# Attention loop: exponential scores 34 slots behind the maxima instead of 26, and a new order of the row stores, loads and reordered copies

## The diff under test

Two lags, a new order of stores and loads, later reordered copies.

LAGX goes from 26 to 34 and LAGV from 31 to 39. Before, the stores of the four kinds stood at slots 29, 41, 35, 46 (kinds 0, 1, 2, 3) and their loads at 33, 43, 38, 49, each load 2 to 4 slots behind its store. Now the stores stand at 29, 38, 47, 58 and the loads at 40, 46, 57 and, for kind 3, at slot 8 of the next batch. GpSimd splits the keys at slots 30 to 35 right behind the queries, and the reordered copies come after both, at 40 to 44 and 47 to 54. Work that hangs on the exponentials (the values, their transposes, the projection, the sum into x) moves 8 to 12 slots later, and the transpose of the gates moves from slot 47 to slot 39. The loop has 12 more slots at its end. The amount of work of each kind is the same. The diff, without the plain renumbering of slots on the engines:

```diff
@@ -35,9 +35,10 @@
 WIN = 64
+STORED, LOADED = (29, 38, 47, 58), (40, 46, 57)
 UNITS = TILES * NU
-LAGX = 26
-LAGV = 31
+LAGX = 34
+LAGV = 39
 NX = NE0 + 2
@@ -476,7 +477,7 @@
             def store_rows(K, kind):
-                sp.wait_ge(split_step, 14 * K + (4, 11, 7, 14)[kind])
+                sp.wait_ge(split_step, 14 * K + (4, 8, 11, 14)[kind])
                 of = (parts, parts2)[kind // 2][:, kind % 2]
@@ -512,11 +513,12 @@
                 if 0 <= k + 1 < B:
-                    for kind, stored, loaded in ((0, 29, 33), (2, 35, 38), (1, 41, 43), (3, 46, 49)):
-                        if l == stored:
-                            store_rows(k + 1, kind)
-                        if l == loaded:
-                            load_rows(k + 1, kind)
+                    if l in STORED:
+                        store_rows(k + 1, STORED.index(l))
+                    if l in LOADED:
+                        load_rows(k + 1, LOADED.index(l))
+                if 0 <= k < B and l == 8:
+                    load_rows(k, 3)
                 if 0 <= k < B:
@@ -655,7 +657,7 @@
             def split(K, side, step):
-                n = 14 * K + 7 * side + step
+                n = 14 * K + 4 * side + step
                 f, (h, m, lo) = qs[side], (parts[:, side, part, :] for part in ((0, 1, 2), (2, 1, 0))[side])
@@ -673,7 +675,7 @@
             def reorder(K, side, part):
-                pool.wait_ge(split_step, 14 * K + 7 * side + 4)
+                pool.wait_ge(split_step, 14 * K + 4 * side + 4)
                 if K and part == 0:
@@ -719,14 +721,14 @@
                             gated_input(k, e)
-                if now and l == 14:
+                if now and l == 22:
                     pool.wait_ge(ms_emptied, filled("v", k))
...
                         values(TPB * k + c)
-                if now and l == 29:
+                if now and l == 37:
                     values(TPB * k + TPB - 1)
-                if l % NU == 13 and 0 <= t - 1 < TILES:
-                    u = t - 1
+                if l % NU == 5 and 0 <= t - 2 < TILES:
+                    u = t - 2
                     pool.wait_ge(ot_step, 2 * u + 2)
@@ -751,12 +753,12 @@
                     split(k + 1, 0, (24, 25, 26, 27).index(l))
-                if nxt and l in (29, 30, 31):
-                    reorder(k + 1, 0, l - 29)
-                if nxt and l in (34, 35, 37, 39):
-                    split(k + 1, 1, (34, 35, 37, 39).index(l))
-                if nxt and l in (42, 43, 44):
-                    reorder(k + 1, 1, l - 42)
+                if nxt and l in (30, 31, 32, 35):
+                    split(k + 1, 1, (30, 31, 32, 35).index(l))
+                if nxt and l in (40, 42, 44):
+                    reorder(k + 1, 0, (40, 42, 44).index(l))
+                if nxt and l in (47, 51, 54):
+                    reorder(k + 1, 1, (47, 51, 54).index(l))
                 if G == -WIN + 50:
@@ -1592,8 +1594,8 @@
                                       ALU.max, negate=True).then_inc(mx_done, 1)
-                t = TPB * k + l // NU - 2
-                if l % NU == 12 and 0 <= t < TILES:
+                t = TPB * k + l // NU - 3
+                if l % NU == 4 and 0 <= t < TILES:
                     dve.wait_ge(av_psum, NC * t + NC)
...
```

More of the change, by code:

```diff
@@ L385, in build @@
         rstd_ready = sem("rstd_ready")
-        SLOTS = range(-WIN, WIN * B + 48)
+        SLOTS = range(-WIN, WIN * B + 60)
         MS_ORDER = {}
@@ L392, in build @@
             for what, at, n in (("xT", 7, k + 1), ("v", V_AT[-1], k), ("lg", 15, k + 1), ("q", 23, k + 1), ("k", 27, k + 1),
-                                ("vT", 31, k - 1), ("so", 39, k - 1), ("back", 43, k - 1), ("gT", 47, k + 1)):
+                                ("gT", 39, k + 1), ("vT", 43, k - 1), ("so", 47, k - 1), ("back", 55, k - 1)):
                 if l == at and 0 <= n < B:
                     MS_ORDER[what, n] = len(MS_ORDER)
-            if G in (55, 59):
-                MS_ORDER["taps", (G - 55) // 4] = len(MS_ORDER)
+            if G in (59, 63):
+                MS_ORDER["taps", (G - 59) // 4] = len(MS_ORDER)
             if l % NU == 3 and 0 <= TPB * k + l // NU - 1 < TILES:
@@ L988, in _ @@
                                   stop=True).then_inc(ms_filled, 1)
-                if was and l == 31:
+                if nxt and l == 39:
+                    pe.wait_ge(ms_emptied, filled("gT", k + 1) - 1)
+                    pe.wait_ge(g18_ready, k + 2)
+                    for c in range(TPB):
+                        mm = pe.transpose(MS[0:NE0 + 2, P * c:P * c + P], g18[:, c, :], ident[:, :])
+                    mm.then_inc(ms_filled, 1)
+                if was and l == 43:
                     pe.wait_ge(ms_emptied, filled("vT", k - 1) - 1)
@@ L995, in _ @@
                     mm.then_inc(ms_filled, 1)
-                if was and l == 39:
+                if was and l == 47:
                     pe.wait_ge(ms_emptied, filled("so", k - 1) - 1)
@@ L999, in _ @@
                     pe.matmul(MS[:, :], w_o[:, :], valsT[:, :], start=True, stop=True).then_inc(ms_filled, 1)
-                if was and l == 43:
+                if was and l == 55:
                     pe.wait_ge(ms_emptied, filled("so", k - 1))
@@ L1004, in _ @@
                     mm.then_inc(ms_filled, 1)
-                if G == 55:
+                if G == 59:
                     pe.wait_ge(pool1, N_POOL1)
@@ L1011, in _ @@
                     mm.then_inc(ms_filled, 1)
-                if G == 59:
+                if G == 63:
                     pe.wait_ge(ms_emptied, filled("taps", 1) - 1)
                     pe.matmul(MS[:, 0:INNER], valid[:, 2, :], bias_rows[:, :], start=True, stop=True).then_inc(ms_filled, 1)
[L1015 to L1020, removed]
             XN, LG_PS = (MA, AV), (MB, FF)
@@ L1324, in _ @@
                         act.wait_ge(ms_filled, filled(what, k + 1))
-                        wait(act, split_step, 14 * k + (4, 11)[side])
+                        wait(act, split_step, 14 * k + (4, 8)[side])
                         to, of = qs[side][:, :], MS[:, :]
@@ L1336, in _ @@
                     act.activation(a128[:, :], nea_pair[:, :], ACT.Exp, scale=float(P)).then_inc(a128_ready, 1)
-                if was and l == 32:
+                if was and l == 44:
                     emptied("vT", k - 1, valsT[:, :], MS[:, :])
-                if nxt and l == 48:
+                if nxt and l == 40:
                     if k >= 1:
@@ L1342, in _ @@
                     emptied("gT", k + 1, gT[(k + 1) % 2][0:NE0 + 2, :], MS[0:NE0 + 2, :])
-                if nxt and l == 49:
+                if nxt and l == 41:
                     act.wait_ge(ms_emptied, filled("gT", k + 1))
@@ L1650, in _ @@
                     dve.scalar_tensor_tensor(sg[:, :], th[:, :], 1.0, fA[:, :], ALU.add, ALU.mult).then_inc(sg_ready, 1)
-                if was and l == 40:
+                if was and l == 48:
                     dve.wait_ge(ms_filled, filled("so", k - 1))
@@ L1654, in _ @@
                     dve.scalar_tensor_tensor(zT[:, :], MS[:, :], b_o[:, 0:1], sg[:, :], ALU.add, ALU.mult).then_inc(ms_emptied, 1)
-                if was and l == 44:
+                if was and l == 56:
                     dve.wait_ge(ms_filled, filled("back", k - 1))
@@ L1659, in _ @@
                                       x_all[:, rows, :], ALU.add).then_inc(ms_emptied, 1)
-                if was and l == 45:
+                if was and l == 57:
                     dve.wait_ge(ms_emptied, filled("back", k - 1))
```

## The computation

```python
x = L0_attn_x                                   # (8, 512, 128)
xn = _layernorm(x)
qkv = (xn @ Wqkv.T + bqkv).reshape(B, 16, S, 24)
q, k, v = jnp.split(qkv, 3, axis=-1)
attn = jax.nn.softmax(jnp.einsum('bhsd,bhtd->bhst', q, k) / math.sqrt(8), axis=-1)
s = jnp.einsum('bhst,bhtd->bhsd', attn, v).reshape(B, S, 128) @ Wo.T + bo
g = _silu(_L0_ffn_ref(xn, ...))                 # softmax gate, top 2 of 16 experts, 2 shared
x = x + s * g
...                                             # second layer
```

## Baseline

| what | value |
|---|---|
| median time (3 runs, 1202.54 to 1212.23) | 1204.4 us |
| profiled execution: own time, span | 1202.77 us, 1200.6 us |
| busy PE, DVE, ACT, POOL | 71%, 58%, 46%, 45% |
| one DMA queue (q1) of SyncE, share of 16 engines | 34.0% |
| attention loop, by the 40 slices | about slices 2 to 26 |

### Profiler output for the unedited kernel

How to read it: one execution, slowest core, us unless ns; L and a number is a source line. 1 busy time by engine, 2 the same in 40 slices (tenths; PEclk the granted TensorE clock), 3 DMA queues, 4 the chain that set the end, 5 groups by cost and what they waited for, 6 DMA issues and landing times.

```text
span 1200.6 us, 18356 instructions
## 1 busy us (share of the span) xinstructions
PE 847.7 (71%) x6570; PEld 419.3 (35%) x6570; DVE 690.9 (58%) x1263; ACT 548.1 (46%) x1067; POOL 538.9 (45%) x621
## 2 busy tenths in 40 slices
PE   0177697597597597597597599849348755889891
PEld 0032232132132132132132133128235434677781
DVE  5735465475475475475475476244988965344337
ACT  1203454364364364454454365534236553566552
POOL 1737248248149149149149053016734686112232
PEclk9999789789799798798798699656778986799996
DMA  6565816716625626626626621010000058788432
GB/s 177 131 159 150 177 63 150 160 64 149 160 76 144 153 74 144 156 78 142 165 66 148 160 64 41 6 10 1 0 1 1 0 140 205 196 242 268 135 88 70
DMA packets 125676, 135.44 MB, mean 113 GB/s; under 512 B 23177, under 2 KB 111138, under 8 KB 123938
## 3 DMA queue, kind: packets, MB, share of 16 engines
q1 hardware_dynamic: 114082, 96.45, 34.0%
q10 hardware_dynamic: 9472, 33.82, 8.8%
q0 software_dynamic: 2048, 4.21, 1.0%
HBM read 97.79 MB, written 36.27 MB: 112 GB/s over the span
## 4 chain that ended last, share of the span: by engine, by line
PE 33%; DMA 25%; DVE 15%; POOL 9%; issue 9%; SPq 6%; ACT 2%; DVEq 0%; ACTq 0%; POOLq 0%
DMA qk_scratch<-parts 13%; DMA QT<-nmT 7%; PE AV L933 6%; PE MX L898 6%; DMA Tt<-k_scratch 4%; DVE nmax L1593 3%; PE FF L923 3%; POOL xs_scratch L845 3%; SPq L512 2%; SPq L482 2%; DVE U L1826 2%; PE MX L1182 2%; POOL xg L710 1%; PE MX L1081 1%; PE EX L909 1%
## 5 line engine op out<-in xcount | busy, mean ns | idle before, releaser
L1593 DVE TENSOR_REDUCE nmax<-MX 128x1 f32<-128x512 f32 x512 | 336.0, 684 | 299.9 <-PE MX L898 297.9
L1307 ACT ACTIVATE E<-EX 128x512 f32<-128x512 f32 x512 | 290.4, 597 | 327.9 <-PE EX L909 310.0
L909 PE MATMUL EX<-QT,KT 51*128 51x512 bf16 x512 | 204.7, 453 | 115.1 <-DMA QT<-nmT 111.2
L898 PE MATMUL MX<-KT,QT 48*128 48x512 bf16 x512 | 203.5, 444 | 57.5 <-DMA KT<-qk_scratch 25.3
L710 POOL TENSOR_TENSOR xg<-xg,xnT 128x512 f32<-128x512 f32 x128 | 164.6, 1295 | 13.8 <-DMA xg<-gate_scratch 13.8
L933 PE MATMUL AV<-E,vp 128*32 128x512 f32 x1024 | 160.1, 702 | 0.7 <-ACT E L1307 0.7
L923 PE MATMUL FF<-xg,w_r 64*128 64x512 f32 x256 | 141.2, 632 | 4.1 <-POOL xg L710 4.1
L924 PE MATMUL MA<-xg,w_r 64*128 64x512 f32 x256 | 142.3, 638 | 0.0
L898 PEld LDWEIGHTS MX<-KT,QT 48*128 48x128 bf16 x512 | 63.9, 146 | 220.3 <-DVE nmax L1593 141.5
L733 POOL TENSOR_TENSOR vals<-OT,rden 128x128 f32<-128x128 f32 x32 | 13.0, 406 | 284.1 <-DVE rden L1601 284.1
L909 PEld LDWEIGHTS EX<-QT,KT 51*128 51x128 bf16 x512 | 62.3, 146 | 144.1 <-DMA QT<-nmT 116.7
(11 more groups left out here) (285 smaller groups left out, 1436.2 us busy)
## 6 DMA issues: line engine op xcount, KB each, us to landing
xg<-gate_scratch ACTq DMA_DIRECT2D x64, 512.0 KB, 4.1
Tt<-k_scratch SPq DMA_DIRECT2D x16, 1024.0 KB, 8.2
qk_scratch<-parts SPq DMA_DIRECT2D x32, 384.0 KB, 7.9
QT<-qk_scratch SPq DMA_DIRECT2D x16, 768.0 KB, 7.8
KT<-qk_scratch SPq DMA_DIRECT2D x16, 768.0 KB, 8.1
qk_scratch<-parts SPq DMA_DIRECT2D x32, 256.0 KB, 8.0
eab<-ea_scratch SPq DMA_DIRECT2D x16, 512.0 KB
qk_scratch<-parts SPq DMA_DIRECT2D x32, 128.0 KB, 8.1
```

Of the source, the lines that this page charges most:

```text
L898: pe.matmul(MX[n % 2][:, :], fixed(QT, 0, NROW, t, h, c), moving(KT, 0, NROW, t, h), start=True, stop=True).then_inc(mx_psum, 1)
L909: pe.matmul(EX[n % 2][:, :], fixed(KT, HALF, AROW, t, h, c), moving(QT, HALF, AROW, t, h), start=True, stop=True).then_inc(ex_psum, 1)
L1307: act.activation(E[:, a % 2, h, :], EX[n % 2][:, :], ACT.Exp, scale=float(HD) ** -0.5).then_inc(e_ready, 1)
L1593: dve.tensor_reduce(nmax[t % 2][:, :, :].rearrange("p h c -> p (h c)")[:, u:u + 1], MX[G % 2][:, :], AX.X, ALU.max, negate=True).then_inc( ...
```

## Timing with the edit

Faster: a run takes 11.0% less time than it did.

The changed kernel takes 1073.0 us (median of 4 runs, 1070.1 to 1074.75) against 1204.1 us; the ratio is 0.890, 95% interval [0.885, 0.894]. The profiled execution took 1070.1 us, its span is 1067.9 us, where the one of before took 1202.77 us with a span of 1200.6 us.

The account below looks back on a forecast made before the run. PE in the attention loop was taken as bound less by its own work than by arrival of the copies of the split maxima. 1204.4 - 110 - 30 - 9 + 6 + 10 = 1071, plus 9 unforeseen: 1080 us, range 1060 to 1112.

Parts of the forecast that it names:

- The main cause: Attention loop: SyncE sat until a store landed before issuing its load; copies of the maxima behind such round trips left late.
- The waits: Attention loop: nearly all of PE's 110.5 us of waits for DMA QT<-nmT, about 16 us per batch, expected to go.
- The slow clock: Behind each wait in the loop: some 3.5 us from 13 us at clock 0.73, about 30 us in all saved.
- The gap: SyncE's stores and loads: 8 to 11 slots, 8.5 to 11.7 us, against a 9.2 us round trip; SyncE hardly blocks.
- The start: Before the first KT rows, where PE waited 25.3 us: one of three round trips falls away, 9 us saved.
- The end: End of the loop: eight more slots of exponentials alone, an estimated 6 us added.
- New waits: In the loop: GpSimd, both splits close together, makes PE wait one or two us a batch for split maxima, 10 us.
- The sum: Whole kernel: 1204.4 - 110 - 30 - 9 + 6 + 10 = 1071 us, before the allowance for unforeseen waits.
- the 9 us added for waits not foreseen: Whole kernel: allowance of 9 us on top of 1071, giving the predicted 1080 us.
- The terms of the loop: Attention loop: 110 us of waits for copies and 30 us of slow clock saved, 10 us of GpSimd waits added.

## Afterwards

### Why the prediction held, and which of its steps did not

The main cause. In the kernel before, the small copies of the split maxima, which TensorE (PE) needs for its exponentials, stood in SyncE's program behind store and load round trips of about 9 us each, packed into slots 29 to 49. The copies that left at 315.77 us left 27.8 us after those before them, where 16 slots take 17 us:

```profile
287.98 3.01 SPq L512 DMA_DIRECT2D QT<-nmT  x4
```

PE waited 111 us in all for such copies. Moving only SyncE's stores and loads to their new slots, with lags and GpSimd as before, took that wait to 6.7 us and the time from 1205.7 to 1118.6 us. With the rest of the new order as well (GpSimd's splits and reordered copies, the earlier transpose of the gates, the later values) it is 1081.3 us, and with the longer lag, the whole change, 1073.0 us. So of the 131 us some 87 belong to SyncE's slots, 37 to the rest of the new order and 8 to the lag, taken in this order. With SyncE's slots and GpSimd's order left as before, the longer lag and the moves of gates and values that stay with it give 52 to 54 us (1152.1 us).

The waits. The prediction had nearly all of 110 us go; no wait of PE for the copies is left in the changed kernel. It named the reason, that SyncE sat for its stores while the copies stood behind. With the copies moved to ScalarE's queue in the kernel before, PE's wait for them was 4.0 us at the old lag and with the same bulk, so neither the amount of bulk nor the lag by itself made them late. That run took 1207 us all the same, since each of the four issues takes 0.74 us on ScalarE, and PE then waited 67.8 us for exponentials. The Trainium skill, page "DMA: Bandwidth & Descriptors", section "Issuing engines are not separate DMA queues", says that issuing from several engines only saves the sequencer's time for the issue, usually small beside the transfer. In this kernel it did more, as the copies no longer stood behind what SyncE had to do first, and the issue time was not small: 3.1 us per tile, some 99 us over the 32 tiles, ahead of work that PE waits for.

The slow clock. The prediction put 30 us on the lower granted clock behind each wait. PE's 6570 matmuls ran 32.1 us shorter in total, and a batch of the loop shows a granted clock of 1.00 (2.4 GHz) where it showed 0.87. The Trainium skill, page "TensorE: Matmul & The Clock Gate", section "What's actually happening", says that the throttled clock is the default and that activity releases it; in the loop the trace agrees, 0.73 in the 13 us behind an 11 us wait before, 1.00 throughout a batch without such waits. Behind the loop it was not so simple (last section), and not all of the 32.1 us are the loop's. From the first copies to the last batch's copies PE's busy time fell by 27.7 us, a part of it because the longer lag moves 24 matmuls out of this stretch; the start and the end gave 4.5 and 4.3 us, and the second layer took 4.4 more. So the size is about right for the loop, and the match with the total is partly chance.

The gap. The prediction said that 8 to 11 slots between a store and its load (14 for the fourth pair, which it left out) help because SyncE then hardly blocks. That step was too narrow. With loads 4 slots behind the stores SyncE blocked 151 us for its stores, as before the change, and the kernel took 1074.2 us. Blocking is harmless where the copies behind it have room; with short gaps and the old lag of 26 the kernel took 1132.3 us, with 48.5 us of waits for the copies. What gains is that the round trips are spread over a batch in place of slots 29 to 49, and then either the gap or the lag.

The start. Predicted -9 us for one round trip less. The wait before the first maxima did fall by 9.0 us (25.3 to 16.3), and they started at 58.2 us in place of about 68 us. But PE then waited 9.4 us for the first gated inputs: the matmuls on them began at 72.8 us, where they had begun at 72.5 us, since the store of the gates, which these inputs hang on, left hardly earlier (59.2 against 60.0 us). By the first copies only 4.6 us were left.

The end. Predicted +6 us for eight more slots of exponentials; the stretch from the last batch's copies to the last sum into x came out 3.5 us shorter (78.9 against 82.4 us). The granted clock goes with the difference, 0.91 over this stretch where it was 0.76. At clocks near that of before the predicted cost is there: four kernels with the lag of 26 took 79.8 to 82.4 us at 0.76 to 0.77, two with the lag of 34 and other slots for the stores or loads 85.4 us at 0.79 and 88.9 us at 0.74. What the prediction did not have is the faster clock at the end, and no run shows what brought it.

New waits. Predicted 10 us, for GpSimd's split of the maxima. That wait fell, 6.2 to 4.8 us; it was VectorE's reductions that PE came to wait for instead, 24.6 to 37.0 us, as the loop runs faster. The size came out: PE's idle time between the first and the last batch's copies fell by 100.6 us, 9.9 less than the waits for the copies that went. The engine did not.

The sum. It came to 1071 us against 1073.0 us measured, and the 9 us added for waits not foreseen were not needed. The terms of the loop were right within a few us; that the whole is nearer still is luck, as the end came out 9.5 us better than its term, the start 4.4 us worse, and the second layer, for which there was no term, 3.7 us longer.

What stays open is which part of the rest of the new order gives its 37 us. Eleven come before the first copies of the maxima and 22.5 in the loop behind them, where PE waited less for gated inputs (13.0 to 2.3 us) and for VectorE's reductions (27.9 to 19.9 us). GpSimd's order, the earlier transpose of the gates and the later values changed together there, and no run took them apart.

### What to carry to other kernels

On an engine that issues transfers in program order, look at what stands behind each wait: small urgent copies behind several store and load round trips are late by their sum, while the same blocked time, spread so that the copies left some 5 us late with 15 us of room, cost 1 us here. Spread the round trips first, and count room as lag plus gap: with the stores spread, either came within 9 us of both, and with neither the kernel took 59 us longer. Moving urgent copies to another engine's queue pays only if that engine can spare the issue time.

### What the runs showed of the hardware that was not expected

In the tail of the kernel before, PE worked in 23.6 of 25 us and still had a granted clock of 0.50 throughout; in the changed kernel it worked in 21.1 of 25 us at 0.92. The columns are length, busy PE, PEld, DVE, ACT, POOL (with instructions), then PEclk, DMA share and GB/s, first before, then after.

```profile
758.00:783.00 25.00, 23.60 (x73) 4.07 (x72) 0.97 (x2) 12.50 (x25) 0.41 (x1) 0.50 0.01 2
```

```profile
622.00:647.00 25.00, 21.06 (x97) 5.12 (x96) 1.94 (x4) 17.42 (x34) 0.81 (x2) 0.92 0.01 2
```

A high busy share is no sign of a high clock here: PE got through 73 matmuls in the first stretch and 97 in the second.

A small copy of 3 KB held the issuing engine 0.71 us on SyncE and 0.74 us on ScalarE, where one exponential of 128 x 512 takes 0.60 us.
